# A macaron block (feed-forward, selective scan, feed-forward): the order of all instructions is planned with a model of TensorE's clock

## The diff under test

The steps, their durations and what they need stay as they are, except that TensorE's durations lose the factor 1.2. A class `Clock` is the planner's own model of a clock that runs at full or half speed, by the modelled work just before (its constants are in the diff). The forward pass of the list scheduler charges TensorE's steps by this clock; the backward pass uses a constant pace, and six paces are tried with 18 rounds each. `replay` then runs each of the 108 orders as fixed queues through the same clock, with three phases and three factors on the delays between engines, and the order with the smallest sum of the three replayed ends is emitted.

```diff
-PE_PACE = 1.2
+CLOCK_WINDOW_NS, CLOCK_SHARE, PACES_BACK = 3413, 0.41, (1.1, 1.15, 1.2, 1.25, 1.3, 1.4)
+REPLAYS = ((0, 1.0), (1100, 1.15), (2200, 1.3))
+
+class Clock:
+    def __init__(self, phase=0):
+        self.full, self.work, self.window_end = False, 0.0, CLOCK_WINDOW_NS - phase
+
+    def run(self, at, work):
+        while work > 0:
+            while at >= self.window_end:
+                self.full, self.work = self.work >= CLOCK_SHARE * CLOCK_WINDOW_NS, 0.0
+                self.window_end += CLOCK_WINDOW_NS
+            pace = 1 if self.full else 2
+            took = min(work * pace, self.window_end - at)
+            at, work, self.work = at + took, work - took / pace, self.work + took / pace
+        return at
...
-        steps[key] = (ns * PE_PACE if engine == "PE" else ns, lag, before)
+        steps[key] = (ns, lag, before)
...
-    def plan(nexts, needs, rank):
+    def plan(nexts, needs, rank, pace, clock=None):
...
-            free[e] = starts[key] + steps[key][0]
+            ns = steps[key][0]
+            took[key] = (clock.run(starts[key], ns) - starts[key] if clock else ns * pace) if e == "PE" else ns
+            free[e] = starts[key] + took[key]
...
+    def replay(order, phase, late):
+        clock, port_free, free = Clock(phase), 0, dict.fromkeys(ENGINES, 0)
+        queues = {e: [(e, *k) for k in order[e]] for e in ENGINES}
...
+            for k, hop in steps[key][2].items():
...
+                when = max(when, ends[k] + (hop and hop + late * steps[k][1]))
...
+            ends[key] = free[e] = clock.run(when, steps[key][0]) if e == "PE" else when + steps[key][0]
...
+        return max(ends.values())
...
-    plans, rank = [], dict.fromkeys(steps, 0)
-    for _ in range(ROUNDS):
-        starts, _, _ = plan(needs, nexts, rank)
-        rank = ends(starts)
-        starts, order, end = plan(nexts, needs, rank)
-        rank = ends(starts)
-        plans.append((end, len(plans), order))
+    plans = []
+    for pace in PACES_BACK:
+        rank = dict.fromkeys(steps, 0)
+        for _ in range(ROUNDS):
+            rank, _ = plan(needs, nexts, rank, pace)
+            rank, order = plan(nexts, needs, rank, pace, Clock())
+            plans.append((sum(replay(order, *how) for how in REPLAYS), len(plans), order))
     return min(plans)[2], uses
```

More of the change, by code:

```diff
@@ L385, in plan @@
         waiting, starts, order = {e: [] for e in ENGINES}, {}, {e: [] for e in ENGINES}
-        port_free = 0
+        port_free, took = 0, {}
         for k in steps:
@@ L405, in plan, with ready @@
                     waiting[k[0]].append((at[k], -rank[k], k))
-        return starts, order, max(free.values())
-    def ends(starts):
-        return {k: starts[k] + steps[k][0] for k in steps}
-    plans, rank = [], dict.fromkeys(steps, 0)
-    for _ in range(ROUNDS):
-        starts, _, _ = plan(needs, nexts, rank)
-        rank = ends(starts)
-        starts, order, end = plan(nexts, needs, rank)
-        rank = ends(starts)
-        plans.append((end, len(plans), order))
+        return {k: starts[k] + took[k] for k in steps}, order
+    def replay(order, phase, late):
+        clock, port_free, free = Clock(phase), 0, dict.fromkeys(ENGINES, 0)
+        queues = {e: [(e, *k) for k in order[e]] for e in ENGINES}
+        at, ends = dict.fromkeys(ENGINES, 0), {}
+        def ready(e):
+            if at[e] == len(queues[e]):
+                return None
+            key, when = queues[e][at[e]], free[e]
+            for k, hop in steps[key][2].items():
+                if k not in ends:
+                    return None
+                when = max(when, ends[k] + (hop and hop + late * steps[k][1]))
+            return when
+        heads = {e: ready(e) for e in ENGINES}
+        while len(ends) < len(steps):
+            _, when, e = min((max(t, port_free) if queues[e][at[e]] in on_port else t, t, e) for e, t in heads.items() if t is not None)
+            key = queues[e][at[e]]
+            when = max(when, port_free) if key in on_port else when
+            ends[key] = free[e] = clock.run(when, steps[key][0]) if e == "PE" else when + steps[key][0]
+            if key in on_port:
+                port_free = free[e]
+            at[e] += 1
+            heads[e] = ready(e)
+            heads.update({o: ready(o) for o, t in heads.items() if t is None})
+        return max(ends.values())
[6 more added lines that the diff above has]
+            plans.append((sum(replay(order, *how) for how in REPLAYS), len(plans), order))
     return min(plans)[2], uses
```

## The program it belongs to

```python
x = x + 0.5 * ffn(layernorm(x))       # x: 16 x 1024 x 256, float32
x = x + mixer(layernorm(x))
x = x + 0.5 * ffn(layernorm(x))

def ffn(x):                           # 256 -> 704 -> 256
    gate, up = q(x) @ q(w_gate).T, q(x) @ q(w_up).T
    return q(silu(gate) * up) @ q(w_down).T
# q: in blocks of 16, scale = max|x| / 6, values rounded to the nearest of +-(0, .5, 1, 1.5, 2, 3, 4, 6) * scale

def mixer(x):                         # 512 inner channels, 16 states each
    u, z = split(rmsnorm(x) @ w_in)
    u = silu(causal_conv4(u) + conv_b)
    dt, B, C = split(u @ w_x)
    delta = softplus(dt @ w_dt + 2 * b_dt)
    h[t] = exp(delta[t] * A) * h[t-1] + delta[t] * u[t] * B[t]
    y[t] = sum over states of h[t] * C[t], + u[t] * D
    return (y * silu(z)) @ w_out + x
```

## Baseline

| | |
|---|---|
| time, median of 3 runs (lowest to highest) | 932.58 us (930.2 to 934.81) |
| profiled execution: time / span of its slowest core | 931.64 us / 929.9 us |
| spans of the 8 cores | 921.2 to 929.9 us |
| busy, share of the span: VectorE (DVE) | 819.0 us, 88% |
| TensorE matmuls (PE) | 720.6 us, 77% |
| ScalarE (ACT) | 490.3 us, 53% |
| GpSimd (POOL) | 484.6 us, 52% |
| mean granted TensorE clock of the slowest core | 0.885 of full speed |

### One profiled run, no edit

How to read it: one execution, slowest core, us unless ns; L and a number is a source line. 1 busy time by engine, 2 the same in 40 slices (tenths; PEclk the granted TensorE clock), 3 DMA queues, 4 the chain that set the end, 5 groups by cost and what they waited for, 6 DMA issues and landing times. The chain is left out here.

```text
span 929.9 us, 9728 instructions; the slowest of 8 cores (921.2 to 929.9 us)
## 1 busy us (share of the span) xinstructions
PE 720.6 (77%) x2900; PEld 447.6 (48%) x2900; DVE 819.0 (88%) x1051; ACT 490.3 (53%) x1018; POOL 484.6 (52%) x357
## 2 busy tenths in 40 slices
PE   0689888669797598787857788798778878869797
PEld 0356445445354356453634464445445545546564
DVE  6699958999999799899899997988999999997673
ACT  3644674567485355865725567466444554442231
POOL 2633306565458765754496457256955565741211
PEclk9999979779778599899788997979879999979897
DMA  8000010000010111001001000000111000100000
GB/s 251 8 1 1 0 36 34 23 23 24 26 32 13 34 29 29 12 23 35 24 12 34 24 24 23 29 22 32 24 28 40 21 30 20 29 6 12 6 12 18
DMA packets 20389, 25.65 MB, mean 28 GB/s; under 512 B 5536, under 2 KB 11552, under 8 KB 20336
## 3 DMA queue, kind: packets, MB, share of 16 engines
q1 hardware_dynamic: 20336, 25.02, 9.2%
HBM read 22.79 MB, written 2.23 MB: 27 GB/s over the span
## 5 line engine op out<-in xcount | busy, mean ns | idle before, releaser
L774 POOL TENSOR_TENSOR state<-du,b_sb 128x1024 f32<-128x1024 f32 x128 | 307.3, 2419 | 209.1 <-PE ps L1147 183.5
L1371 DVE TENSOR_TENSOR_SCAN state<-ps,state 128x1024 f32<-128x1024 f32 x128 | 291.8, 2280 | 12.9 <-ACT ps L970 11.5
L1147 PE MATMUL ps<-ident,state 128*128 128x128 f32 x1024 | 190.6, 316 | 127.2 <-DVE y L1394 106.6
L970 ACT ACTIVATE ps<-delta,a_neg 128x511 f32<-128x511 f32 x256 | 166.8, 683 | 164.1 <-DVE state L1371 163.8
L1147 PEld LDWEIGHTS ps<-ident,state 128*128 128x128 f32 x1024 | 133.4, 159 | 245.8 <-DVE y L1394 179.7
L1211 PE MATMUL ps<-wgu,xqT 128*128 128x352 f32 x512 | 189.9, 502 | 10.6 <-ACT xqT L1007 5.2
L1394 DVE SCALAR_TENSOR_TENSOR y<-ps,csb,y 128x512 f32<-128x512 f32 x192 | 141.1, 735 | 26.1 <-PE ps L1147 25.5
L1211 PEld LDWEIGHTS ps<-wgu,xqT 128*128 128x128 f32 x512 | 97.1, 207 | 62.2 <-issue 25.6
L1238 PE MATMUL ps<-wd,hqT 128*128 128x256 f32 (+1 forms) x384 | 103.6, 407 | 5.3 <-ACT hqT L1045 5.3
L807 POOL TENSOR_TENSOR hq<-hq,h_scale 128x704 f32<-128x704 f32 x32 | 44.9, 1404 | 108.1 <-DVE hq L547 108.1
L1238 PEld LDWEIGHTS ps<-wd,hqT 128*128 128x128 f32 (+1 forms) x384 | 71.3, 199 | 31.8 <-issue 13.7
(11 more groups left out here) (149 smaller groups left out, 1021.3 us busy)
## 6 DMA issues: line engine op xcount, KB each, us to landing
b_sb<-b_rows SPq DMA_DIRECT2D x64, 256.0 KB, 3.1
tokens<-in_L_attn_x SPq DMA_DIRECT2D x4, 512.0 KB, 10.6
out<-tokens SPq DMA_DIRECT2D x16, 128.0 KB, 1.7
win<-in_L_attn_w_in SPq DMA_DIRECT2D x1, 1024.0 KB, 10.4
y<-in_L_ffn_w_down SPq DMA_DIRECT2D x1, 704.0 KB, 9.2
delta<-in_L_ffn_w_gate SPq DMA_DIRECT2D x1, 512.0 KB, 4.8
du<-in_L_ffn_w_up SPq DMA_DIRECT2D x1, 512.0 KB, 9.8
wout<-in_L_attn_w_out SPq DMA_DIRECT2D x1, 512.0 KB, 9.4
```

What stands on the lines that cost most here:

```text
L774: ins = G.tensor_tensor(state[:, m % NST, of, :], du[:, u % 2, of, :], b_sb[:, m % NB, :].unsqueeze(1).to_broadcast([P, ND // 2, UT]), ALU ...
L970: A.activation(decay[:, c % NDEC, 1:], delta[:, u % 2, d, 1:], ACT.Exp, scale=a_neg[:, d, n:n + 1])\
L1147: last = T.transpose(bank(TURNED[k % len(TURNED)])[:, d * P:(d + 1) * P], state[:, m % NST, d, k * P:(k + 1) * P], ident[:, :])
L1371: V.tensor_tensor_scan(flat(state[:, m % NST, of, :]), flat(decay[:, at:at + ND // 2, :]), flat(state[:, m % NST, of, :]), 0.0, ALU.mult, ...
```

## On the chip

The kernel now needs 4.0% less time.

| | before | after |
|---|---|---|
| time, median of 4 runs each (lowest to highest) | 931.39 us (929.52 to 934.81) | 894.10 us (893.81 to 894.84) |
| ratio, 95% interval | | 0.9597 (0.9566 to 0.9628) |
| spans of the 8 cores in the profiled execution | 921.2 to 929.9 us | 888.2 to 892.5 us |

The account below looks back on a forecast made before the run. VectorE was taken to bound 100 to 850 us, and TensorE's gate and down products the end from 850 us. 932.6 - 5 (middle) - 3 (end) = about 925 us, range 910 to 942.

Parts of the forecast that it names:

- its first sentence: Whole kernel: only the order in five queues changes, so engines' busy times stay and only the bounding engine's idle time can move.
- The term it did put a price on: 100 to 850 us: VectorE's waits for TensorE cost about 32 us; about 10 won back, half lost again, 5 us net.
- The end: From 850 us: TensorE's gate and down products carry the chain, a tile every 9.3 us; choice by replayed length trims 3 us.
- The rival on the other side: End: one more feed-forward tile left uncovered, 9.3 us more, nothing won mid-kernel, about 942 us; slower by over 0.5%: chance 0.26.
- The fear that the planner would choose at random: Planner: a model mistaking when the clock falls would choose at random among orders differing by as much; no chance of its own.

## Looking back

### Why the prediction was wrong

The prediction was 925 us with a range of 910 to 942; the kernel took 894.1 us, 4.0% less than before. The direction was right, and so was the stretch where most of it lies; the size was too small by a factor of nearly five (8 us forecast, 37 us measured).

The step that failed is its first sentence: that an order can move only idle time, since the instructions are the same and the engines' busy times stay. VectorE's busy time fell by 17.6 us, nearly half of the 37.4 us between the spans, and that is the main cause. In these traces an operation of VectorE that is issued while GpSimd's drive (the product that a scan takes in) is running mostly stays on VectorE till that drive is done: a quantization step of 0.42 us took 2.28 us and ended 0.28 us behind the drive. Before, 37 of VectorE's instructions were held up behind GpSimd, by 42.5 us over the medians of their kind; after, 24 by 25.2 us. The 17.3 us between the two are the whole drop of the busy time. VectorE's idle time, all that the prediction let move, fell by 19.8 us: 9.3 us at the end, 6.9 in the scans, 3.6 ahead of the first scan. The rows to see it were there: in the trace of the kernel before, two of the quantization steps on xq, a feed-forward's input, have means of 736 and 664 ns where their medians are 418 and 416, and the list of shortest, median and longest duration shows steps of 2.6 and 3.4 us at once.

That the hold-ups cost time, and are no companion of something else, was shown by taking them away. With GpSimd's drives cut to an eighth of their columns (so that the factor B is left out of the result), what is held up behind drives falls from 29.8 to 0.8 us in the old order, and that order took 907.3 us in place of 931.4; the new one took 890.1 us in place of 894.1. It isn't that VectorE had waited for the drives: its scans were idle 0.6 us for them in the kernel before, and in the scans of the old order all that the cut saved was VectorE's busy time (643.5 to 618.8 us). The cut took away 20.1 of the 37.3 us between the orders. That is no second measure of the same hold-ups: in the new order the cut also lowered VectorE's busy time by 16.3 us, but 13.1 us of it came back as idle time. What hold-ups behind drives alone explain of the 37 us is, by their excess over the medians, 29.8 - 16.4 = 13.4 us, and 3.9 us more lie behind GpSimd's other operations.

The Trainium skill, "SBUF — State Buffer", section "Who interferes with whom", says that a VectorE instruction with two SBUF inputs contends with a GpSimd instruction that reads SBUF, and that the one issued second blocks for the whole of the other. The trace agrees: the second of the two ended 0.28 us behind the first, and the scans, whose decay is in PSUM, stay between 2220 and 2292 ns in all 128.

The term it did put a price on, VectorE's waits for TensorE's products (10 of 32 us to be won, 5 net), gave nothing: they were 31.9 us and are 31.6 us. The waits for ScalarE's decays fell from 11.5 to 7.4 us. That VectorE's idle time in the scans fell by 6.9 us, close to the 5 us forecast, is chance, for it came by other waits.

The end was put at 3 us and gave 11.1 us (94.8 to 83.7 us). The mechanism was another than the pace of its tiles, which stays at 9.3 us; as many tiles are left for it, 8. The last unit's output projection starts 13.9 us behind the last scan in place of 22.0 us, which is 8.1 of the 11.1 us: one tile less is finished between the two. With the drives cut the end keeps its 11 us of difference, so this part is separate from the length of the drives. The remaining 6 us of the 37 lie in the head and the scans, where one tile more is done ahead of the first scan; they weren't split further.

The rival on the other side, one more tile at the end, did not occur. The fear that the planner would choose at random among its 108 orders was wrong: its second best order took 902.4 us, its median order 925.0 us, its best 894.1 us.

On the planner's side, no part alone brings the gain. With a constant pace of 1.2 in place of the clock in the forward pass, but the 108 tries and the choice by replay kept, the kernel took 928.5 us against 929.0 us for the kernel before beside it; with the clock in the forward pass and 18 tries chosen as before, 920.7 us; with the old constant set to 1.1, 924.5 us; with the median of the 108 orders, 925.0 us. It takes orders planned on a clock that falls and rises and a choice among many of them. Why that choice meets fewer hold-ups is argued, not shown: the planner keeps VectorE's and GpSimd's operations on the shared memory apart in its own time, which helps on the chip only as far as its times hold there. A choice by a replay that leaves the shared memory out wasn't run, nor a choice among the 108 by the planned end in place of the replay.

### What to carry to other kernels

Busy time isn't work: before a change of order is taken to move idle time alone, look at the shortest, median and longest duration of each operation. Where the longest is several medians, as here, look at what the other engines did at that moment: it can be a hold-up, and then it is part of what a new order can win. Where VectorE bounds a stretch and GpSimd works beside it on SBUF, count those hold-ups and price them by the excess over the median. The span needn't gain as much: here 22.9 us less of busy time gave 24.2 us of span in one order, and 16.3 us gave 3.2 us in the other, where other waits came in their place. A planner's search is worth as much as its replay can rank orders: here 108 tries planned at a constant pace gave nothing, and planned with the clock they lay 31 us apart between the median and the best.

### What the runs showed of the hardware

- One operation of 0.42 us held up by a 2.35 us drive took 2.28 us; the longest of the quantization steps on xq took 3.36 us. All 14 that were held up in the kernel before ended 0.28 to 0.29 us behind a GpSimd operation.
- Operations with a single tensor as input were held up too: VectorE's TENSOR_SCALAR on 128x44 values takes 178 ns at the median and took 1950 ns at the longest in the kernel before.
- TensorE's clock can rise when another engine is held up less: with the old order and GpSimd's drives alone shortened, TensorE's busy time for the same matmuls fell from 720.6 to 705.2 us and its granted clock rose from 0.885 to 0.904. With the changed order the same cut did not do this (705.6 to 705.2 us, 0.898 to 0.902). The clock has two levels, 1.2 and 2.4 GHz, so a mean of 0.885 is 23% of the span at the lower one, and of 0.904 19%. The Trainium skill, "TensorE: Matmul & The Clock Gate", section "What's actually happening", says that the level is set by how busy the engine has been just before; the old order's trace goes that way, with TensorE idle for 148.4 us of the scans before and for 141.4 us with the drives cut.
- The cores' spans ran from 921.2 to 929.9 us before and from 888.2 to 892.5 us after, though they all run the same program on the same amount of data.
